# A fused cross-attention and FFN block: first loads in halves, moved waits, and two more fp32r split tiles

**Profiler page.** The page is one execution under the profiler, slowest core; times in us unless marked ns, Lnnn a source line. Parts: engine busy times, 40 slices in busy tenths (PEclk is TensorE's granted clock), DMA queues, the critical chain, the costliest instruction groups (busy, mean ns, idle before and its releaser), DMA issues.

```text
span 163.9 us, 2936 instructions; the slowest of 8 cores (162.6 to 163.9 us)
## 1 busy us (share of the span) xinstructions
PE 156.0 (95%) x1102; PEld 137.3 (84%) x1102; DVE 112.9 (69%) x193; ACT 77.6 (47%) x202; POOL 115.9 (71%) x73
## 2 busy tenths in 40 slices
PE   7889999999999999999999999999999997998982
PEld 7778889798888889789996999988987975877962
DVE  0143779889487439959989988479695995345873
ACT  3205364654853977037834771079405822653020
POOL 0061288999999999999599979958597283055350
PEclk9999999999999999999999999999999999999999
DMA  3899999999896492645640043003400000000003
GB/s 80 269 303 312 337 343 307 368 341 323 215 293 252 184 366 57 245 118 202 229 161 0 0 136 124 0 0 130 132 0 0 0 2 0 4 0 0 4 0 128
DMA packets 8030, 24.44 MB, mean 149 GB/s; under 512 B 1040, under 2 KB 1552, under 8 KB 7888
## 3 DMA queue, kind: packets, MB, share of 16 engines
q1 hardware_dynamic: 7632, 23.92, 44.1%
q0 software_dynamic: 96, 0.26, 0.5%
q10 hardware_dynamic: 288, 0.07, 0.2%
HBM read 23.73 MB, written 0.52 MB: 148 GB/s over the span
## 4 chain that ended last, share of the span: by engine, by line
PE 68%; DVE 14%; POOL 5%; DMA 5%; issue 4%; ACT 2%; DVEq 0%; SPq 0%; POOLq 0%; ACTq 0%
PE pO L464 14%; PE pQ L358 6%; PE pQ L360 5%; PE pQ L359 5%; PE pS L423 5%; DVE qx L806 5%; DMA KW<-wk 5%; PE pQ L316 4%; PE pS L310 4%; PE pV L454 3%; PE pO L316 3%; DVE qT L800 2%; PE pKV L316 2%; PE pKV L402 2%; PE pV L490 2%
## 5 line engine op out<-in xcount | busy, mean ns | idle before, releaser
L1059 POOL TENSOR_TENSOR OL<-OR,OH 128x1024 fp32r<-128x1024 f32 x16 | 38.4, 2425 | 15.3 <-ACT OH L635 15.3
L1063 POOL TENSOR_TENSOR QL<-QW,QH 128x1024 fp32r<-128x1024 f32 x14 | 34.7, 2481 | 6.4 <-ACT QH L666 6.4
L358 PE MATMUL pQ<-XH,QH 128*128 128x256 f32 x112 | 33.0, 295 | 0.0
L359 PE MATMUL pQ<-XL,QH 128*128 128x256 f32 x112 | 31.6, 282 | 0.0
L360 PE MATMUL pQ<-XH,QL 128*128 128x256 f32 x112 | 31.6, 282 | 0.0
L1081 POOL TENSOR_TENSOR qT<-qT,qx 128x512 f32<-128x512 f32 x16 | 20.7, 1294 | 6.5 <-DVE qx L806 6.5
L677 ACT ACTIVATE pS<-pS,nmx 128x64 f32<-128x64 f32 x64 | 18.7, 299 | 13.2 <-DVE nmx L835 13.2
L358 PEld LDWEIGHTS pQ<-XH,QH 128*128 128x128 f32 x112 | 21.4, 191 | 2.4 <-issue 1.9
L464 PE MATMUL pO<-OH,AH 128*128 128x512 f32 x56 | 22.6, 403 | 0.0
L806 DVE TENSOR_TENSOR qx<-pQ,SIN 64x512 f32<-64x512 f32 x32 | 22.0, 688 | 0.7
L464 PE MATMUL pO<-OL,AH 128*128 128x512 f32 x56 | 21.9, 391 | 0.0
(11 more groups left out here) (150 smaller groups left out, 323.2 us busy)
## 6 DMA issues: line engine op xcount, KB each, us to landing
QW<-wq SPq DMA_DIRECT2D x16, 512.0 KB, 9.9
OR<-wo SPq DMA_DIRECT2D x16, 512.0 KB, 5.9
KW<-wk SPq DMA_DIRECT2D x8, 256.0 KB, 9.9
VW<-wv SPq DMA_DIRECT2D x4, 512.0 KB, 11.2
fk<-fkT SPq DMA_DIRECT2D x1, 1024.0 KB, 17.4
CT<-ctxT SPq DMA_DIRECT2D x1, 512.0 KB, 5.8
acc<-x SPq DMA_DIRECT2D x2, 256.0 KB, 8.5
bias<-fbias SPq DMA_DIRECT2D x1, 256.0 KB, 6.3
```

Of the source, the lines that this page charges most:

```text
L358: pe.matmul(dst, high, XH[:, k], start=k == 0, stop=False)
L359: pe.matmul(dst, high, XL[:, k], start=False, stop=False)
L1059: pool.tensor_tensor(OL[:, r], OR[:, j % O_RAW], OH[:, r].bitcast(F32), ALU.subtract).then_inc(g_ol, 1)
L1063: pool.tensor_tensor(QL[:, i % SPLIT_RING], QW[:, i % Q_RING], QH[:, i % SPLIT_RING].bitcast(F32), ALU.subtract).then_inc(g_ql, 1)
```

**Timings so far.**

| | before |
|---|---|
| median time | 166.17 us |
| lowest time | 166.03 us |
| profiled execution | 165.74 us |
| its span, slowest core | 163.9 us |
| TensorE matmuls busy (PE) | 156.0 us, 95% |
| GpSimd busy (POOL) | 115.9 us, 71% |
| VectorE busy (DVE) | 112.9 us, 69% |
| ScalarE busy (ACT) | 77.6 us, 47% |
| granted TensorE clock | full in all 40 slices |

**Computes.**

```python
def block(x, ctx, pos, mask, Wq, Wk, Wv, Wo, F, bias):     # x, ctx (32, 64, 512)
    h = layernorm(x)
    q = rope(heads(h @ Wq), pos)       # 32 heads of 128
    k = rope(heads(ctx @ Wk), pos)     # 8 key heads of 128, each for 4 query heads
    v = heads(ctx @ Wv)
    p = softmax(where(mask == 0, -1e9, q @ k.T / sqrt(128)))
    x = x + merge(p @ v) @ Wo
    return x + layernorm(x) @ mxfp4(F) + bias    # F quantised in blocks of 32
```

**Change tried.** The context and the first value tile's weights are loaded in two halves each, with the first key tile's weights between the context's halves, and TensorE waits for each half alone. Query tile 1 and key tile 2 become split products, with their ScalarE and GpSimd steps. Key tile 1 goes ahead of the transposes of x, and the rope rows are transposed right behind these, into another bank and no longer behind the copies of x. There are 46 warm-up matmuls in place of 62. In the last steps the order of FFN transposes, output products, waits for the low parts of Wo, VectorE's rope steps and FFN rounding, and ScalarE's copies is changed.

```diff
--- before.py
+++ after.py
@@ -31,17 +31,17 @@
 
 
 Q_RING = 6
-Q_SPLIT = 2
+Q_SPLIT = 1
 SPLIT_RING = 3
 O_RAW = 4
 O_RING = 4
 K_RING = 4
-K_SPLIT = 3
+K_SPLIT = 2
 
 
 MASKED = -3.0e38
 
-WARM_UP = 62
+WARM_UP = 46
 
 SCALES = 6
 ROUND = 6
@@ -52,6 +52,8 @@
 OUT_LOW_BY_VECTOR = ()
 
 FFN_TILES = EMB // 128
+
+FIRST, REST = slice(0, KC // 2), slice(KC // 2, KC)
 
 COLUMNS = slice(0, EMB // 2), slice(EMB // 2, EMB)
 
@@ -155,7 +157,8 @@
         pV = pb("pV", [128, 2, 512])
 
 
-        d_pos, d_eye, d_fk, d_bias, d_mask, d_c = (sem(n) for n in ("d_pos", "d_eye", "d_fk", "d_bias", "d_mask", "d_c"))
+        d_pos, d_eye, d_fk, d_bias, d_mask = (sem(n) for n in ("d_pos", "d_eye", "d_fk", "d_bias", "d_mask"))
+        d_c, d_v0 = [sem(f"d_c{i}") for i in range(2)], sem("d_v0first")
         d_x, d_cs = ([sem(f"{n}{t}") for t in range(TILES)] for n in ("d_x", "d_cs"))
         d_out = [sem(f"d_out{i}") for i in range(3)]
         d_q, d_k = [sem(f"d_q{r}") for r in range(Q_RING)], [sem(f"d_k{r}") for r in range(K_RING)]
@@ -251,9 +254,11 @@
                     sp.wait_ge(v_ol if by_vector else g_ol, j - O_RAW + 1 - (0 if by_vector else len(OUT_LOW_BY_VECTOR)))
                 sp.dma_start(OR[:, j % O_RAW], wo[j]).then_inc(d_o[j % O_RAW], 16)
 
-            sp.dma_start(CT[:, :, :], ctxT).then_inc(d_c, 16)
+            sp.dma_start(CT[:, FIRST], ctxT[:, FIRST]).then_inc(d_c[0], 16)
             load_k(0)
-            load_v(0)
+            sp.dma_start(CT[:, REST], ctxT[:, REST]).then_inc(d_c[1], 16)
+            sp.dma_start(VW[:, 0, FIRST], wv[0][:, FIRST]).then_inc(d_v0, 16)
+            sp.dma_start(VW[:, 0, REST], wv[0][:, REST]).then_inc(d_v[0], 16)
             sp.dma_start(acc[:, 0], x[0]).then_inc(d_x[0], 16)
             sp.dma_start(acc[:, 1], x[1]).then_inc(d_x[1], 16)
             load_k(1)
@@ -322,9 +327,8 @@
 
             def turn_rope(t):
 
-                pe.wait_ge(a_xt, TILES)
                 pe.wait_ge(d_cs[t], 16)
-                turn(pV[:, t], rope_rows[:, t], 2).then_inc(e_cst, 1)
+                turn(pS[:, 256 * t:256 * t + 256], rope_rows[:, t], 2).then_inc(e_cst, 1)
 
             def kv_bank(use):
                 before = kv_freed(use)
@@ -367,9 +371,14 @@
                 if g >= K_SPLIT:
                     return project_split_k(g)
                 r = g % K_RING
+                pe.wait_ge(d_k[r], 16 * (g // K_RING) + 16)
                 if g == 0:
-                    pe.wait_ge(d_c, 16)
-                pe.wait_ge(d_k[r], 16 * (g // K_RING) + 16)
+                    for k in range(KC):
+                        if k in (FIRST.start, REST.start):
+                            pe.wait_ge(d_c[k // 2], 16)
+                        made = pe.matmul(k_bank(g)[:, 0:TOKENS], KW[:, r, k], CT[:, k], start=k == 0, stop=k == KC - 1)
+                    made.then_inc(e_k, 1)
+                    return
                 product(k_bank(g)[:, 0:TOKENS], KW[:, r], CT).then_inc(e_k, 1)
 
             def project_split_k(g):
@@ -387,9 +396,13 @@
                 if p:
                     kv_bank(("v", p))
                     return project_split_v(p)
-                pe.wait_ge(d_v[p], 16)
+                pe.wait_ge(d_v0, 16)
                 for t in range(TILES):
-                    made = product(v_bank(p)[:, 256 * t:256 * t + 256], CT[:, :, 128 * t:128 * t + 128], VW[:, p % 2])
+                    for k in range(KC):
+                        if t == 0 and k == REST.start:
+                            pe.wait_ge(d_v[0], 16)
+                        made = pe.matmul(v_bank(p)[:, 256 * t:256 * t + 256], CT[:, k, 128 * t:128 * t + 128],
+                                         VW[:, p % 2, k], start=k == 0, stop=k == KC - 1)
                 made.then_inc(e_v, 1)
 
             def project_split_v(p):
@@ -455,7 +468,7 @@
                     if t == TILES - 1 or g == GROUPS - 1:
                         made.then_inc(e_pv, 1)
 
-            def project_o(g, t, halves=(0, 1)):
+            def project_o(g, t, halves=(0, 1), parts="both"):
 
                 heads = [h for j in halves for h in (2 * j, 2 * j + 1)]
 
@@ -470,9 +483,12 @@
                 pe.wait_ge(a_ah, values_made(g, t))
                 for made in o_low_made(g):
                     pe.wait_ge(*made)
-                for h in heads:
-                    product(AH, OH, h)
-                    product(AH, OL, h)
+                if parts != "low":
+                    for h in heads:
+                        product(AH, OH, h)
+                        product(AH, OL, h)
+                if parts == "high":
+                    return
                 pe.wait_ge(v_al, values_made(g, t))
                 for h in heads:
                     made = product(AL, OH, h)
@@ -486,6 +502,8 @@
                 def heads(i, a, o, first, last):
                     c, dst = COLUMNS[i], last_o_banks[t][i]
                     for h in range(PER_GROUP):
+                        if t == 0 and i == 0 and o is OL and h % 2 == 0:
+                            pe.wait_ge(g_ol, 2 * g + h // 2 + 1)
                         r = (2 * g + h // 2) % O_RING
                         made = pe.matmul(dst, a[:, g % 2, 4 * t + h].rearrange("p b q -> p (b q)"), o[:, r, h % 2, c],
                                          start=first and h == 0, stop=last and h == PER_GROUP - 1)
@@ -500,8 +518,6 @@
                 highs(0)
                 if t == 0:
                     highs(1)
-                    for made in o_low_made(g):
-                        pe.wait_ge(*made)
                 for i in range(2):
                     if t and i:
                         highs(1)
@@ -531,10 +547,7 @@
 
             def first_steps():
 
-                project_k(1)
                 project_q(0)
-                turn_rope(0)
-                turn_rope(1)
                 project_q(1)
                 project_q(2)
                 project_q(3)
@@ -594,13 +607,14 @@
                 scores(n)
                 project_o(n - 2, 1, (0,))
                 turn_scores(n)
-                turn_w4(w4_tile(n + 1))
                 project_o(n - 2, 1, (1,))
                 project_o(n - 1, 0)
                 project_o(n - 1, 1, (0,))
                 turn_probs(n)
-                project_o(n - 1, 1, (1,))
+                turn_w4(w4_tile(n + 1))
+                project_o(n - 1, 1, (1,), "high")
                 values(n)
+                project_o(n - 1, 1, (1,), "low")
                 last_project_o(0)
                 last_project_o(1)
 
@@ -611,8 +625,11 @@
             project_k(0)
             project_v(0)
             pe.wait_ge(d_eye, 16)
+            project_k(1)
             turn_x(0)
             turn_x(1)
+            turn_rope(0)
+            turn_rope(1)
             first_steps()
             for g in range(3, GROUPS - 1):
                 step(g)
@@ -644,7 +661,8 @@
                 act.copy(XH[:, :, :], XT[:, :, :]).then_inc(a_xh, 1)
 
             def context_high():
-                act.wait_ge(d_c, 16)
+                act.wait_ge(d_c[0], 16)
+                act.wait_ge(d_c[1], 16)
                 act.copy(CH[:, :, :], CT[:, :, :]).then_inc(a_ch, 1)
 
             def k_high(g):
@@ -666,9 +684,9 @@
                 act.copy(QH[:, i % SPLIT_RING], QW[:, i % Q_RING]).then_inc(a_qh, 1)
 
             def rope(t):
-                act.wait_ge(e_cst, t + 1)
+                act.wait_ge(e_cst, TILES)
                 for i, to in enumerate((COS, SIN)):
-                    act.copy(to[:, 128 * t:128 * t + 128], pV[:, t, 128 * i:128 * i + 128]).then_inc(a_cs, 1)
+                    act.copy(to[:, 128 * t:128 * t + 128], pS[:, 256 * t + 128 * i:256 * t + 128 * i + 128]).then_inc(a_cs, 1)
 
             def exponentials(g):
                 act.wait_ge(v_mx, g + 1)
@@ -715,10 +733,12 @@
             x_copy(0)
             x_copy(1)
             x_high()
-            q_high(2)
             rope(0)
             rope(1)
+            q_high(1)
+            q_high(2)
             q_high(3)
+            k_high(2)
             q_high(4)
             q_high(5)
             value_weight_high(1)
@@ -767,8 +787,8 @@
             out_high(g - 1)
             exponentials(g)
             o_high(2 * g)
+            probs_high(g)
             w4_copy(w4_tile(g + 1))
-            probs_high(g)
             o_high(2 * g + 1)
             out_high(g)
             for t in range(TILES):
@@ -982,18 +1002,18 @@
             query_cos(0)
             key_cos(0)
             query_cos(1)
-            key_cos(1)
             dve.wait_ge(d_mask, 16)
             dve.tensor_scalar(mk[:, :], raw_mask[:, :], 0.0, None, ALU.is_equal).then_inc(v_mk, 1)
             query_cos(2)
             masked(0)
+            key_cos(1)
+            maximum(0)
             query_cos(3)
-            maximum(0)
+            probabilities(0)
             key_cos(2)
             query_cos(4)
-            probabilities(0)
+            probs_low(0)
             query_cos(5)
-            probs_low(0)
```

(16 more changed lines are left out.)

**After the run.** Run time went up by 3.1%.

The changed kernel took 171.30 us as the median of four runs (170.58 to 171.99), against 166.03 and 166.17 us of before. The ratio is 1.031, with a 95% interval of 1.024 to 1.039: slower by 3%. Left out of every ratio are runs in which the cores of one die showed a lower clock than the others, and two of the ten runs of the changed kernel with its splits undone (167.83 and 167.95 us, over 1.5% above its fastest); two cores of such a die are left out of the figures of each of the two experiments that edit the kernel before.

The account below looks back on a forecast made before the run. TensorE was taken to bound the kernel. Gains of 2.9 us, less 0.9 us for the gather and 0.6 us of GpSimd waits, gave a net 1.4 us off: 164.8 us, between 162.3 and 166.7 us.

Parts of the forecast that it names:

- most is slack: GpSimd's added subtractions, 3.6 us where it is above 90% busy: mostly slack, 0.6 us of waits around the first output products.
- strongest way to the other side: Late gather also delays query tile 1's split; GpSimd's 3.6 us reaches TensorE, less 2.9 us, plus 0.9 us: 167.8 us.
- the 2.9 us of gains: Sum of the gains on TensorE: split products 1.1 us, start 1.0 us, end 0.8 us.
- The start: First key product's 1.29 us wait for weights: half the context ahead lets its first half start earlier, 1.0 us gained.
- The late gather: Rope turns ahead of the first query product wait for the second gather, landing at about 17.4 us: 0.9 us lost.
- The split products: Query tile from about 3.5 to 2.9 us, key tile from about 1.9 to 1.44 us on TensorE: together 1.1 us gained.
- The end: TensorE's 0.9 us wait for PL at the end gets work put into it: 0.8 us gained.

**Why the prediction was wrong.**

**The main cause: GpSimd.** The change gives it two more subtractions, 2.39 and 1.26 us, in a stretch from about 19 to 75 us in which it is hardly ever idle: in the kernel before no pause above 0.1 us stands between 28 us and the scores of the fourth group, on any core. The kernel before was bound by TensorE there, but by 0.3 us only. With the two subtractions the scores of the fourth group started on average at 75.4 instead of 72.0 us. With only that much idle work put on GpSimd in the kernel before, nothing else touched, they started at 74.7 us and the kernel was 1.021 times as long; with the two splits taken out of the changed kernel they started at 72.1 us and the ratio was 0.998. On the slowest core 3.1 us of the 5.5 us lie ahead of these scores, 1.5 us are a fall of the clock behind them, 1.4 us a VectorE subtraction that GpSimd kept out, and 0.5 us were given back at the end.

**The step that failed** is the sentence that of GpSimd's 3.6 us "most is slack", with 0.6 us of waits counted. The size of the work was right (3.65 us); the room for it was not read from any row, only a busy share above 90% was named. The room was 0.28 us at one place, which two rows of the timeline of before show: the sum that the scores need ended at 72.37 us, they started at 72.70 us, and where they wait for the sum they start 0.05 us behind its end. The prediction looked for waits in the kernel before, and there a wait that nearly happens leaves no trace. Its strongest way to the other side, 167.8 us, did have all 3.6 us reaching TensorE; it took the 2.9 us of gains off that, had no clock in it, and was put outside the range.

**The clock was not in the sum.** After TensorE's waits of about 2 us the granted clock fell to half for 3.4 us on seven of eight cores; on the slowest core that cost 1.5 us (17.3 us against 15.85 us from the fourth to the fifth scores). With the same subtractions added to the kernel before, the wait was 1.67 us, and the clock fell on one of six cores.

**The start gave nothing, where 1.0 us was counted.** The first key product started 1.6 us earlier on average (5.8 against 7.4 us), but on the slowest core it then waited 1.2 us for the second half of the context, and the value product 0.8 us for its weights; on average the value product started at 9.4 us, before at 9.5 us. Up to there TensorE needs the same bytes as before, and dividing the loads moved the wait. The first query product even started at 16.6 us, before at 15.9 us. Key tile 1 now stands ahead of the transposes of x and no longer fills the time in which ScalarE copies these; the rope turns (0.6 us) fill a part of it, and 0.3 us of waiting is left. With the splits undone and the divided loads kept the kernel took what it had taken before (0.998). And with the splits in, GpSimd's first subtraction could start 1.6 us earlier without these moved calls: in the kernel before with the splits alone it started at 17.6 us, in the changed kernel at 19.2 us.

**The late gather, counted as 0.9 us of loss,** came on one core of eight in the profiled execution (a wait of 1.0 us). It was worked out from the slowest core of one execution, where the positions landed at 6.8 us; on the slowest core of the changed kernel they landed at 4.0 us. The 1.0 us of gain and the 0.9 us of loss all but cancel in the sum, so these two misses moved the forecast little; that is luck.

**The split products** were counted as 1.1 us. The query tile's 0.6 us came out: three split query tiles took 8.8 us of TensorE's stream, 2.9 us each, where a plain one takes 3.5 us. Of the key tile's 0.5 us only 0.3 us came: from the first to the second scores, where key tile 2 lies, the kernel before with the splits alone took 13.55 us and before 13.85 us. The changed kernel took 13.2 us there, as a wait of 0.3 us for VectorE's probabilities is gone with the moved calls; with the splits undone it took 13.5 us. **The end** gave 0.5 us of the 0.8 us: the wait for the low part of the probabilities went, and TensorE still waited for GpSimd, 0.7 to 0.8 us ahead of the last scores and 0.5 us in the last output products.

The products' gain cannot show while another engine leads in the stretch they lie in: a TensorE stream that is shorter there only waits longer. The end lies behind that stretch, and its 0.5 us did show.

**What to carry to other kernels.**

Before work is moved from one engine to another, find on the timeline the instruction of the receiving engine that the bounding engine needs next, and read how far ahead of its use it ends: that distance, not the busy share of the span, is the room there is. Here an engine with 71% of the span had 0.28 us of room in a stretch. And count a wait of the matmul engine of about 2 us as possibly longer than itself, as the granted clock can fall behind it (here about 1.5 us more on seven of eight cores, and nothing on the eighth).

**What the runs showed of the hardware.**

VectorE and GpSimd kept each other out. In the changed kernel one VectorE subtraction of 128x1024 with both inputs in SBUF took 3.49 us on core 2, and 1.36 us on core 1, where GpSimd's subtraction began 0.23 us after it and took 3.40 us instead of 2.38 us. Timeline of core 2, then of core 1:

```profile
92.87 3.49 DVE L916 TENSOR_TENSOR VWL<-VW,VWH 128x1024 fp32r<-128x1024 f32 x1
...
92.89 2.38 POOL L1091 TENSOR_TENSOR QL<-QW,QH 128x1024 fp32r<-128x1024 f32 x1
```

```profile
92.66 1.36 DVE L916 TENSOR_TENSOR VWL<-VW,VWH 128x1024 fp32r<-128x1024 f32 x1
...
92.89 3.40 POOL L1091 TENSOR_TENSOR QL<-QW,QH 128x1024 fp32r<-128x1024 f32 x1
```

The one that was kept out took about its own time and what was left of the other's: 2.38 + 1.22 = 3.60 us against 3.49 us measured, with the 1.22 us that VectorE takes for such a subtraction alone. In the kernel before VectorE had the first turn on all eight cores (1.34 to 1.35 us), in the changed kernel on six. On core 2 the masked scores came late for it, TensorE waited 1.2 us for them, and the fifth to the sixth scores took 19.95 instead of 18.52 us. The Trainium skill (SBUF — State Buffer, SBUF: two separate sides) says that the two share a pair of ports as an exclusive lock, and that a VectorE instruction with two SBUF inputs takes part in it; the lengths in these rows agree. Which of the two began first on core 2 they do not show: the recorded starts are 0.02 us apart.
